# Order of the first loads, fills and first group of an attention and expert kernel, and the place of pair 0's residual and norm in its last group

## The chip, the cores and the metric

One Trainium2 chip, eight cores, the same program on each, every core with its own 4 of the 32 batch entries; the cores exchange nothing. The metric is the time of one execution in device microseconds, that of the slowest core. A core has TensorE (PE), VectorE (DVE), ScalarE (ACT), GpSimd (POOL) and SyncE (SP). Each takes its instructions in the written order, and waits on semaphores where the program says so.

## The reference

x and c are 32 x 64 x 256 (batch, channels, positions), all float32.

```python
x = x + tanh(g_xattn) * xattn(layernorm(x), ctx)      # norm over the 256 positions
x = x + tanh(g_ffn) * ffn(layernorm(x))

def xattn(x, c):                       # 8 heads of 8 channels
    q, k, v = split_heads(Wq x + bq), split_heads(Wk c + bk), split_heads(Wv c + bv)
    q, k = rotary(q), rotary(k)        # t*cos + swapped(t)*sin
    p = softmax(q @ k.T / sqrt(8))     # 256 x 256 per batch entry and head
    return Wo (p @ v) + bo

def ffn(x):                            # rows are channels, 256 wide; 8 experts, hidden 176
    s = x @ Wg.T; top-2 experts, w = softmax of their two scores
    return sum_e w_e * (silu(x @ W1[e].T) * (x @ W2[e].T)) @ W3[e].T
```

## The kernel before

A core holds its 4 batch entries as 2 pairs; a pair is one tile of 128 rows (2 entries x 64 channels) by 256 positions. `xt` and `ct` are x and the context, `wp` five 128 x 128 projection matrices (k, k swapped, q, q swapped, v), `tab` the rotary tables and biases, `cst` the selector masks `sel`, an identity and an index row, `gts` the two gates, `wo` the output matrix.

Start. x is normed: VectorE's statistics and moments (`norm_stats`, `norm_moments`), GpSimd's root (`inverse_root`), VectorE's `norm_x`. `project_k(p)`, `project_q(p, ., r)` and `project_v(p)` fill PSUM. Pair 0 is rotated by VectorE (`rotate`; its k remainder by GpSimd, semaphore `k_rest`), pair 1 by ScalarE's `copy_rope(i)` and GpSimd's `rotate(i)`. Before that, fills: kM with zeros and a quarter with ones, sel_r (into which `copy_sel(g)` copies the masks), vE, mpl.

Attention. The 16 heads of a pair make 4 groups of 4 heads, 8 groups in all. For group n TensorE stacks k and q with the selectors (`stack_k`, `stack_q`); ScalarE copies q (`copy_q`) and masks k for heads 0 and 1, VectorE's `mask_k` does heads 2 and 3. For each head h, `score(n, h)` makes a PSUM bank of scores, and VectorE's `row_max(n, h)` their negated row maxima. `add_max(n)` adds the four maxima to the stacked q as more rows of the contraction, `copy_qm(n)` copies the result, `score_t(n, h)` makes the transposed, shifted scores, ScalarE's `expo(n, h)` their exponentials, and `weigh(n, s)` multiplies them with vE, which also holds columns of ones for the sums. Two groups make a region r; VectorE's `normalise(r, k)`, k = 0 to 3, transposes, divides by the sums and transposes back. Both score banks and both transposed banks are used in turn: score(n, h) waits for the row maximum two before it, score_t for the exponential two before it.

Experts. Four regions done, `project_out(p)` (needs normalise(2p + 1, 3)), VectorE's `residual(p)`, `residual_stats(p)`, GpSimd's root, `norm_x1(p)`, `turn_x2(p)` (transpose), ScalarE's `copy_x2(p)` and VectorE's `split_x2(p)` give the input of `up(p, c, kind)`: 6 matmuls each for a fourth of the hidden units; kind 1 of c = 0 also gives the router's scores (`choose`, `route`). Then `tanh`, `glu_u`, `glu_v`, `turn_h`, `round_h`, `split_h` and `down`. Pair 1's residual follows among pair 0's expert work. The expert weights come through four buffers `w_raw`, which GpSimd splits in two parts (`split_up`, `split_down`); its queue is: fills, root 0, k remainder, root 1, rotate(0), rotate(1), residuals, 8 split_up, split_down(0), root of pair 0's second norm, two split_down, root of pair 1's, split_down(3).

The order on every engine is written out by hand. `last` is group 7. The lines that the rows name: L261 warm matmuls, L266 project, L279 project_v, L299 and L308 stack_k and stack_q, L320 score, L330 add_max, L342 score_t, L357 weigh, L365 project_out, L371 turn_x2, L567 copy_sel, L583 copy_v, L718 norm_x, L771 row_max, L786 the multiply of normalise, L795 residual, L806 norm_x1, L957 and L959 the root, L982 and L984 split_up, L989 and L991 split_down, L999 the fill of vE.

## Time and profile before

| | |
|---|---|
| three timed runs | 90.97, 91.02, 90.97 us, median 90.97 |
| profiled execution | 90.66 us |
| its span on the slowest core, core 4 | 88.5 us |
| spans of the eight cores | 86.3 to 88.5 us |
| outside the span | 2.16 us |
| loads before the expert weights | 10 DMAs, all on SP's queue |

The rows further down are from this one execution, of core 4 where no other core is named.
### The profile page before, as it was taken

Reading aid. Unit: us, or ns where it says so; the run is one execution under the profiler, and the core shown is the slowest. Engines: PE = TensorE matmul, PEld = TensorE weight load, DVE = VectorE, ACT = ScalarE, POOL = GpSimd, SP = SyncE. Lnnn points to the kernel's source line nnn. Section 1 sums busy time; section 2 is a strip of 40 time slices with the busy share of each in tenths; the row PEclk is TensorE's granted clock in tenths of the full one; section 3 lists DMA queues with packets and bytes.
Section 4 is the critical chain, followed back from the end, with each engine's and each line's share of the span. In section 5 each row is a group of like instructions: output and inputs, shape, how many; then the busy total and the mean of one; then the engine's idle time right before and its main releaser. Section 6 shows DMA issues by size and latency. Waiting matters only on the chain.

```text
span 88.5 us, 1623 instructions; the slowest of 8 cores (86.3 to 88.5 us)
## 1 busy us (share of the span) xinstructions
PE 75.7 (86%) x536; PEld 59.8 (68%) x537; DVE 65.9 (74%) x154; ACT 46.6 (53%) x101; POOL 46.1 (52%) x55
## 2 busy tenths in 40 slices
PE   4920799656998999999999996699999999999980
PEld 1400689535977776767676553497798999999970
DVE  5427988578678979999999958439999868759430
ACT  6590294491487979776979565332324341034400
POOL 7519258769999999999960039940019300000000
PEclk9996558997599999999999999999999999999999
DMA  0989992000014665455450000000000000001001
GB/s 24 157 211 264 275 310 85 0 0 0 0 15 148 163 171 144 122 120 140 150 158 0 0 0 0 7 0 0 0 0 0 0 7 0 0 0 59 0 0 59
DMA packets 3463, 6.17 MB, mean 70 GB/s; under 512 B 640, under 2 KB 1664, under 8 KB 3456
## 3 DMA queue, kind: packets, MB, share of 16 engines
q1 hardware_dynamic: 3456, 6.08, 25.4%
q8 instruction: 4, 0.07, 0.4%
q14 instruction: 3, 0.02, 0.1%
HBM read 5.82 MB, written 0.26 MB: 69 GB/s over the span
## 4 chain that ended last, share of the span: by engine, by line
PE 68%; DVE 17%; DMA 4%; issue 4%; ACT 2%; POOL 1%; SPq 1%; DVEq 0%; ACTq 0%; POOLq 0%
PE s_bank L320 9%; PE s_bank L379 9%; PE stk_bank L379 9%; PE pv_bank L357 8%; PE st_bank L342 7%; DVE mpl L771 6%; PE pv_bank L426 4%; PE aux L426 4%; DMA xt<-in_x_dram 4%; DVE kM L763 3%; PE st_bank L266 3%; PE st_bank L416 3%; DVE xn L718 2%; PE aux L266 2%; PE stk_bank L330 2%
## 5 line engine op out<-in xcount | busy, mean ns | idle before, releaser
L771 DVE TENSOR_REDUCE mpl<-s_bank 128x2 fp32r<-128x512 f32 x32 | 21.3, 687 | 4.0 <-PE s_bank L320 3.2
L608 ACT ACTIVATE probs<-st_bank 128x512 f32<-128x512 f32 x32 | 18.8, 592 | 5.3 <-PE st_bank L342 5.1
L320 PE MATMUL s_bank<-kM,qS 128*128 128x256 f32 x64 | 14.7, 315 | 3.0 <-DVE mpl L771 2.1
L342 PE MATMUL st_bank<-qM,kM 128*128 128x256 f32 x64 | 14.3, 310 | 0.1
L984 POOL TENSOR_TENSOR wup_lo<-w_raw,wup_hi 128x704 fp32r<-128x704 f32 (+1 forms) x8 | 13.7, 1713 | 0.7
L320 PEld LDWEIGHTS s_bank<-kM,qS 128*128 128x128 f32 x64 | 10.3, 199 | 5.1 <-issue 3.6
L342 PEld LDWEIGHTS st_bank<-qM,kM 128*128 128x128 f32 x64 | 9.8, 193 | 5.6 <-issue 3.1
L957 POOL TENSOR_SCALAR veps<-mv 128x1 f32<-128x1 f32 x4 | 1.0, 242 | 18.0 <-DVE mv L802 14.1
L357 PE MATMUL pv_bank<-probs,vE 128*32 128x256 f32 x128 | 10.0, 390 | 0.0
L763 DVE CAST kM<-stk_bank 24x256 fp32r<-24x256 f32 x16 | 6.8, 425 | 1.1 <-ACT qS L589 0.6
L991 POOL TENSOR_TENSOR wdn_lo<-w_raw,wdn_hi 128x704 fp32r<-128x704 f32 x4 | 6.9, 1718 | 0.3
L633 ACT ACTIVATE hT_hi<-st_bank 128x512 fp32r<-128x512 f32 (+1 forms) x6 | 3.4, 563 | 7.0 <-PE st_bank L416 6.9
L266 PE MATMUL st_bank<-xn,wp 128*128 128x256 f32 x8 | 3.2, 522 | 4.2 <-DVE xn L718 4.2
L595 ACT ACTIVATE kM<-stk_bank 24x256 fp32r<-24x256 f32 x16 | 5.9, 368 | 1.4 <-PE stk_bank L299 1.2
L982 POOL TENSOR_SCALAR wup_hi<-w_raw 128x704 fp32r<-128x704 f32 (+1 forms) x8 | 6.3, 786 | 0.0
L266 PEld LDWEIGHTS st_bank<-xn,wp 128*128 128x128 f32 x8 | 1.8, 256 | 4.9 <-issue 4.7
L867 DVE TENSOR_TENSOR hT_lo<-st_bank,hT_hi 128x512 fp32r<-128x512 f32 (+1 forms) x6 | 3.8, 640 | 1.2 <-ACT hT_hi L633 1.2
L602 ACT ACTIVATE qM<-stk_bank 128x256 fp32r<-128x256 f32 x8 | 3.1, 384 | 3.0 <-PE stk_bank L330 2.9
L567 ACT ACTIVATE sel_r<-cst 32x512 fp32r<-32x512 f32 x4 | 2.5, 627 | 3.9 <-DMA cst<-in_table_c_dram 3.9
L626 ACT ACTIVATE rot_a<-s_bank 128x352 f32<-128x352 f32 x4 | 1.9, 464 | 4.5 <-PE s_bank L379 4.5
L357 PEld LDWEIGHTS pv_bank<-probs,vE 128*32 128x32 f32 x128 | 2.6, 108 | 2.3 <-issue 0.4
L379 PE MATMUL stk_bank<-wup_hi,xT_hi 128*128 128x352 f32 x16 | 4.2, 342 | 0.0
(123 smaller groups left out, 182.1 us busy)
## 6 DMA issues: line engine op xcount, KB each, us to landing
w_raw<-in_w_up_dram SPq DMA_DIRECT2D x6, 352.0 KB, 3.9
w_raw<-in_w_down_dram SPq DMA_DIRECT2D x4, 352.0 KB, 3.1
w_raw<-in_w_up_dram SPq DMA_DIRECT2D x2, 356.0 KB, 7.3
cst<-in_table_c_dram SPq DMA_DIRECT2D x1, 324.0 KB, 6.5
tab<-in_table_a_dram SPq DMA_DIRECT2D x1, 258.5 KB, 5.2
ct<-in_ctx_dram SPq DMA_DIRECT2D x2, 128.0 KB, 3.8
xt<-in_x_dram SPq DMA_DIRECT2D x2, 128.0 KB, 4.5
out_dram<-res SPq DMA_DIRECT2D x2, 128.0 KB, 1.7
```

Of the source, the lines that this page charges most:

```text
L266: pe.matmul(to[:, r * T:(r + 1) * T], wp[:, 2 * i + r, :], src, start=True, stop=True).then_inc(done, 1)
L320: mm = pe.matmul(s_bank[h % 2][:, t * T:(t + 1) * T], qS[:, n % KBUF, t * P:(t + 1) * P], kM[:, n % KBUF, h, :], start=True, stop=True)
L342: mm = pe.matmul(st_bank[h % 2][:, s * T:(s + 1) * T], kM[:, n % KBUF, h, s * P:(s + 1) * P], qM[:, n % 2, :], start=True, stop=True)
L357: mm = pe.matmul(pv_bank[Q * j:Q * j + Q, 0:T], vE[:, p, s, g * GH + j, :], probs[:, n % 2, j, s, :], start=first, stop=last_one)
L379: mm = pe.matmul(to, a[i](k), b[j](k), start=(first and n == 0 and k == 0), stop=(last and n == 2 and k == KD - 1))
L426: mm = pe.matmul(y_bank[p][:, 0:T], a[:, j % HBUF, i * P:(i + 1) * P], w[:, b0 + i, :], start=(b0 + i == 0 and m == 0), stop=(b0 + i == FC ...
L608: nc.scalar.activation(probs[:, n % 2, h, :, :].rearrange("p s t -> p (s t)"), st_bank[h % 2][:], ACT.Exp, scale=SCALE).then_inc(exp_done, 1)
L763: nc.vector.tensor_copy(kM[rows, n % KBUF, j, :], k_stack(n)[rows]).then_inc(k_masked_v, 1)
L771: nc.vector.tensor_reduce(mpl[:, n % 2, :, Q * h + MROW], s_bank[h % 2][:].rearrange("p (t s) -> p t s", t=TC), AX.X, ALU.max, negate=True ...
L982: nc.gpsimd.tensor_scalar(up_piece(wup_hi, i), load_raw(i), 1.0, 0.0, ALU.mult, ALU.add).then_inc(up_rounded, 1)
L984: nc.gpsimd.tensor_tensor(up_piece(wup_lo, i), load_raw(i), up_piece(wup_hi, i).bitcast(F32), ALU.subtract).then_inc(up_split, 1)
L991: nc.gpsimd.tensor_tensor(dn_piece(wdn_lo, i), load_raw(UP_LOADS + i), dn_piece(wdn_hi, i).bitcast(F32), ALU.subtract).then_inc(dn_split, 1)
```

## The change

SP's queue issues x of pair 0 first; c of both pairs and the second part of wp move to ScalarE's queue, ahead of its table load. VectorE fills mpl before the statistics of pair 0 and takes the statistics of pair 1 out of the rotation; its mask of group 0 and the first two row maxima come before norm_x(1). GpSimd fills vE before the root of pair 0 and writes vE's ones after the k remainder. ScalarE copies two selectors before the first masks and two behind the masks of group 1, and the gates' tanh after them. On TensorE the bias product (`project_bv`, now into st_bank[1]) and project_q(1) move behind scores of group 0; the wait for the gates moves from score(0, 1) to score_t(0, 1).

In the last two groups normalise(1, 3) moves from group 7 into group 6, project_out(0) from behind score(7, 3) to behind score(7, 1), residual(0) and its statistics between row maxima 1 and 2 of group 7, norm_x1(0) ahead of normalise(2, .), turn_x2(0) ahead of score_t(7, 0), and the first products of `up` are placed between the last weighs. ScalarE's copy_x2(0) comes before the exponentials of group 7, and exp_gate(0) and tanh(0) before the last of them. No computation is added or removed.

```diff
...
 def _(sp):
-    sp.dma_start(ct[:, 0, :], c_d[0]).then_inc(c_in[0], 16)
+    sp.dma_start(xt[:, 0, :], x_d[0]).then_inc(x_in[0], 16)
     sp.dma_start(wp[:, 0:2, :], w_proj[:, 0:2, :]).then_inc(wp_in[0], 16)
-    sp.dma_start(xt[:, 0, :], x_d[0]).then_inc(x_in[0], 16)
-    sp.dma_start(wp[:, 2:5, :], w_proj[:, 2:5, :]).then_inc(wp_in[1], 16)
     sp.dma_start(tab[:], table_a).then_inc(tab_in, 16)
     sp.dma_start(xt[:, 1, :], x_d[1]).then_inc(x_in[1], 16)
-    sp.dma_start(ct[:, 1, :], c_d[1]).then_inc(c_in[1], 16)
     sp.dma_start(cst[:], table_c).then_inc(cst_in, 16)
...
+    def project_bv(to):
...
+        pe.wait_ge(small_in, 32)
+        for b in range(2):
+            mm = pe.matmul(to[b * C:(b + 1) * C, 0:1], wo[:, 0:C], wo[:, C:C + 1], start=True, stop=True)
+        mm.then_inc(bv_projected, 1)
...
             pe.wait_ge(rope_copied, 4)
+        if n == 0 and h == 1:
+            pe.wait_ge(gates_ready, 1)
         if 4 * n + h >= 2:
...
-    pe.wait_ge(small_in, 32)
-    for b in range(2):
-        mm = pe.matmul(s_bank[1][b * C:(b + 1) * C, 0:1], wo[:, 0:C], wo[:, C:C + 1], start=True, stop=True)
-    mm.then_inc(bv_projected, 1)
     stack_k(0)
     stack_q(0)
-    project_q(1, st_bank[0], 0)
     score(0, 0)
-    pe.wait_ge(gates_ready, 1)
     score(0, 1)
-    project_q(1, st_bank[0], 1)
     stack_k(1)
     stack_q(1)
-    pe.wait_ge(rope_copied, 2)
...
+    project_bv(st_bank[1])
     score(0, 2)
     score(0, 3)
+    for r in range(2):
+        project_q(1, st_bank[0], r)
     score(1, 0)
+    pe.wait_ge(rope_copied, 2)
     score(1, 1)
...
     score(last, 1)
+    project_out(0)
     weigh(last - 3, 1)
...
     score(last, 3)
-    project_out(0)
     score_t(last - 1, 2)
...
     weigh(last - 2, 1)
+    turn_x2(0)
     score_t(last, 0)
     score_t(last, 1)
+    up(0, 0, 1)
     weigh(last - 1, 0)
-    turn_x2(0)
     score_t(last, 2)
+    up(0, 0, 0)
     weigh(last - 1, 1)
     score_t(last, 3)
-    up(0, 0, 1)
-    up(0, 0, 0)
+    up(0, 1, 0)
     weigh(last, 0)
     weigh(last, 1)
-    up(0, 1, 0)
     up(0, 1, 1)
...
+    act.dma_start(ct[:, 0, :], c_d[0]).then_inc(c_in[0], 16)
+    act.dma_start(wp[:, 2:5, :], w_proj[:, 2:5, :]).then_inc(wp_in[1], 16)
+    act.dma_start(ct[:, 1, :], c_d[1]).then_inc(c_in[1], 16)
     act.wait_ge(pool_consts, 1)
...
     act.wait_ge(sel_zeroed, 1)
-    for g in range(GPP):
+    for g in range(2):
         copy_sel(g)
-    act.wait_ge(small_in, 32)
-    nc.scalar.activation(tg[:], gts[:], ACT.Tanh).then_inc(tanh_g, 1)
-    copy_rope(0)
     act.wait_ge(k_ones, 1)
...
     copy_q(0)
-    copy_rope(1)
+    copy_rope(0)
     copy_q(1)
...
         mask_k(1, j)
+    act.wait_ge(small_in, 32)
+    nc.scalar.activation(tg[:], gts[:], ACT.Tanh).then_inc(tanh_g, 1)
+    for g in range(2, GPP):
+        copy_sel(g)
+    copy_rope(1)
     for p in range(PAIRS):
...
     expo(last - 1, 3)
+    copy_x2(0)
     expo(last, 0)
     expo(last, 1)
-    copy_x2(0)
     expo(last, 2)
-    expo(last, 3)
...
     tanh(0)
+    expo(last, 3)
     tanh(1)
...
         hi(0, 3)
-        norm_stats(1)
         products(1, 0)
         products(1, 1)
-        norm_moments(1)
         add(1, 6)
...
         nc.vector.memset(kM[:, i].bitcast(F32), 0.0).then_inc(k_zeroed, 1)
+    nc.vector.memset(mpl[:].bitcast(F32), 0.0).then_inc(m_zeroed, 1)
     norm_stats(0)
...
     rotate()
-    norm_x(1)
-    nc.vector.memset(mpl[:].bitcast(F32), 0.0).then_inc(m_zeroed, 1)
+    mask_k(0)
+    norm_stats(1)
+    norm_moments(1)
     dve.wait_ge(cst_in, 16)
     nc.vector.tensor_copy(ident_r[:], ident).then_inc(ident_ready, 1)
+    row_max(0, 0)
+    row_max(0, 1)
+    norm_x(1)
+    row_max(0, 2)
+    row_max(0, 3)
+    mask_k(1)
     dve.wait_ge(tanh_g, 1)
     dve.wait_ge(bv_projected, 1)
-    nc.vector.tensor_scalar(tgo[:], s_bank[1][:, 0:1], bias[4], tg[:, 0:1], ALU.add, ALU.mult)
+    nc.vector.tensor_scalar(tgo[:], st_bank[1][:, 0:1], bias[4], tg[:, 0:1], ALU.add, ALU.mult)
     nc.vector.tensor_scalar(tgh[:], tg[:, 1:2], 0.5, None, ALU.mult).then_inc(gates_ready, 1)
-    mask_k(0)
-    for n in range(GROUPS):
+    for n in range(1, GROUPS):
         r = n // SLOTS - 2
         row_max(n, 0)
-        if r >= 0 and n % SLOTS == 1:
+        if r == 0 and n % SLOTS == 1:
             normalise(r, 3)
         row_max(n, 1)
-        if n == 0:
-            mask_k(1)
         if r >= 0 and n % SLOTS == 0:
             normalise(r, 0)
+        if n == GROUPS - 1:
+            residual(0)
+            residual_stats(0)
         row_max(n, 2)
...
             normalise(r, 2)
+            if r == 1:
+                normalise(r, 3)
         row_max(n, 3)
-        if n and n < GROUPS - 1:
+        if n < GROUPS - 1:
             mask_k(n + 1)
-    residual(0)
-    residual_stats(0)
-    for k in range(4):
-        normalise(REGIONS - 2, k)
     norm_x1(0)
+    normalise(REGIONS - 2, 0)
+    normalise(REGIONS - 2, 1)
     split_x2(0)
+    normalise(REGIONS - 2, 2)
+    normalise(REGIONS - 2, 3)
     choose(0)
...
     glu_u(0)
+    glu_v(0)
     for k in range(4):
...
-    glu_v(0)
     glu_u(1)
...
     pool.wait_ge(pool_consts, 1)
+    nc.gpsimd.memset(vE[:], 0.0).then_inc(v_zeroed, 1)
     inverse_root(0, ln1, root1, mv, veps, rstd)
-    nc.gpsimd.memset(vE[:], 0.0).then_inc(v_zeroed, 1)
...
+    pool.wait_ge(rope[0], 4)
+    nc.gpsimd.tensor_tensor(kq_lo[:, 0, 0, :], rot_a[:, 0, 0, :], kq_hi[:, 0, 0, :].bitcast(F32),
+                            ALU.subtract).then_inc(k_rest, 1)
     pool.wait_ge(v_zeroed, 1)
...
-    pool.wait_ge(rope[0], 4)
-    nc.gpsimd.tensor_tensor(kq_lo[:, 0, 0, :], rot_a[:, 0, 0, :], kq_hi[:, 0, 0, :].bitcast(F32),
-                            ALU.subtract).then_inc(k_rest, 1)
     pool.wait_ge(tab_in, 16)
...
```

## Rows read from the trace of the kernel before

**Rows 1.** The page: busy time of each engine.

```profile
PE 75.7 (86%) x536; PEld 59.8 (68%) x537; DVE 65.9 (74%) x154; ACT 46.6 (53%) x101; POOL 46.1 (52%) x55
```

**Rows 2.** Spans and granted clocks of two of the eight cores.

```profile
core 2: 86.3 us, clock 0.980
...
core 4: 88.5 us, clock 0.942
```

**Rows 3.** Timeline, core 4, start: start us, us, engine line operation [idle before].

```profile
3.71 1.16 PE L266 MATMUL st_bank<-ct,wp 128*128 128x256 f32 x4
...
7.21 1.80 POOL L999 MEMSET vE<- 128x2048 f32 x1
...
7.29 1.86 DVE L718 TENSOR_SCALAR xn<-xt,mv,rstd 128x256 f32<-128x256 f32 x1 [1.09 <-POOL rstd L959]
...
10.55 2.58 ACT L567 ACTIVATE sel_r<-cst 32x512 fp32r<-32x512 f32 x4 [3.85 <-DMA cst<-in_table_c_dram]
...
11.14 1.91 PE L266 MATMUL aux<-ct,wp 128*128 128x256 f32 x4
...
12.85 1.65 PE L279 MATMUL pv_bank<-wp,ct 128*128 128x128 f32 x8
...
13.51 0.41 DVE L718 TENSOR_SCALAR xn<-xt,mv,rstd 128x256 f32<-128x256 f32 x1
...
14.64 0.39 PE L299 MATMUL stk_bank<-kq_hi,sel_r 128*128 128x256 f32 x1
...
16.57 0.71 PE L320 MATMUL s_bank<-kM,qS 128*128 128x256 f32 x4 [0.76 <-ACT qS L589]
...
20.72 1.36 PE L320 MATMUL s_bank<-kM,qS 128*128 128x256 f32 x4 [1.73 <-DVE mpl L771]
...
22.71 0.78 POOL L982 TENSOR_SCALAR wup_hi<-w_raw 128x712 fp32r<-128x712 f32 x1
...
23.08 0.63 PE L342 MATMUL st_bank<-qM,kM 128*128 128x256 f32 x2
```

**Rows 4.** Stretches of core 4: busy us by engine, granted clock, DMA share, GB/s.

```profile
2.50:5.00 2.50, 2.50 (x9) 1.08 (x7) 0.77 (x1) 1.68 (x2) 0.95 (x1) 1.00 0.93 145
...
10.00:12.50 2.50, 2.50 (x8) 1.96 (x7) 2.14 (x7) 1.88 (x3) 0.73 (x1) 0.50 0.98 287
...
22.50:23.00 0.50, 0.50 (x2) 0.41 (x3) 0.31 (x1) 0.32 (x1) 0.50 (x2) 0.50 0.00 0
```

**Rows 5.** Timeline, core 4: one multiply at 37 us, then the end stage.

```profile
37.18 1.00 DVE L786 TENSOR_TENSOR oT<-oT,rden 128x128 f32<-128x128 f32 x1
...
51.01 0.47 DVE L795 SCALAR_TENSOR_TENSOR x<-aux,tg,xres 128x256 f32<-128x256 f32 x1
...
51.88 0.44 PE L330 MATMUL stk_bank<-ident_r,mpl 128*128 128x128 f32 x2
...
54.08 1.75 POOL L991 TENSOR_TENSOR wdn_lo<-w_raw,wdn_hi 128x704 fp32r<-128x704 f32 x1
...
54.70 1.28 DVE L806 TENSOR_SCALAR xn<-x,mv,rstd 128x256 f32<-128x256 f32 x1
...
56.03 0.44 PE L371 MATMUL aux<-cst,xn 128*128 128x128 f32 x2 [1.56 <-DVE xn L806]
```

**Rows 6.** DMA issues: tile, queue, size, median us from issue to landing.

```profile
cst<-in_table_c_dram SPq DMA_DIRECT2D x1, 324.0 KB, 6.5
...
wp<-in_w_proj_dram SPq DMA_DIRECT2D x1, 192.0 KB, 4.8
...
wp<-in_w_proj_dram SPq DMA_DIRECT2D x1, 128.0 KB, 2.5
```

**Rows 7.** Timeline of core 0: project_k(0) at half clock.

```profile
3.94 2.08 PE L266 MATMUL st_bank<-ct,wp 128*128 128x256 f32 x4
```

**Rows 8.** Timeline of core 2: first score and first transposed score.

```profile
15.17 0.71 PE L320 MATMUL s_bank<-kM,qS 128*128 128x256 f32 x4 [0.75 <-ACT qS L589]
...
21.04 0.50 PE L342 MATMUL st_bank<-qM,kM 128*128 128x256 f32 x2
```

## Prediction

> **What bounds the kernel now.** I read the page first. TensorE is busy 86% of an 88.5 us span, VectorE 74% [rows 1], so on average nothing is free; what a reordering is worth has to be read stage by stage. Next the spans of the cores: the slowest took 88.5 us at a mean granted clock of 0.942, the fastest 86.3 us at 0.980 [rows 2]. The same program, 2.2 us apart. Then the chain of waits in order of time and, beside it, the timeline up to the first transposed score. From about 58 us on the chain is TensorE almost without a break, and the change removes no work there. What can move lies in the first 23 us and around 50 to 60 us.
>
> In the start [rows 3] the reader is to see four things. First, the norm of pair 0 took 1.86 us where the same instruction for pair 1 took 0.41 us: it began at 7.29 us beside GpSimd's fill of vE, which ran from 7.21 to 9.01 us, and ended just after it. Second, TensorE had nothing from 4.9 us until that norm, and then ran the projections at a granted clock of 0.50, the 1.2 GHz level [rows 4]: 1.91 us for project_k(1) and 1.65 us for project_v, against 1.16 us for the four matmul records of project_k(0) at 3.71 us, at the 2.4 GHz level. The first stacking could start only at 14.64 us. Third, ScalarE waited 3.85 us for the table cst and copied all four selectors (2.58 us) before anything else. Fourth, the first score ran at 16.57 us, and the first transposed score, where the steady pattern of the groups starts, at 23.08 us.
>
> In the end stage [rows 5] VectorE's residual and norm of pair 0 come after the last row maximum; norm_x1(0) began at 54.70 us beside GpSimd's 1.75 us split and ended 0.15 us after it; turn_x2(0) waited for it and TensorE stood 1.56 us.
>
> **The change, part by part.** The sum is made on core 4's execution: 90.66 us, span 88.5 us, 2.16 us outside it. The median of the three timed runs is 90.97 us, 0.31 us higher.
>
> *First norm.* x of pair 0 becomes the first load of SP's queue, and c of pair 0 the first of ScalarE's. Before, the load in second place landed at 1.16 + 2.5 = 3.7 us [rows 6]; for the first place I take 3.5. VectorE's added fill of mpl (0.48 us, moved up) ends at 3.92 us, statistics and moments take 0.43 + 0.18, so they are ready at 4.6. GpSimd now fills vE before it waits for them: 1.64 + 1.81 + 1.80 = 5.25 us. Then 0.22 + 0.57 us for the root with its gaps, 6.2 us, and the norm, with no GpSimd work beside it, 0.41: ready at 6.65 us instead of 9.15.
>
> *First loads.* The two halves of wp and the two c now come by two queues. Before, the fourth load, wp's second part, was issued at 2.10 us and took 4.8, so it landed at 6.9; the eighth, cst, 4.00 + 6.5 = 10.5 [rows 6]. From 2.5 us on the DMA engines were over 0.9 busy [rows 4], so a second queue gives no bandwidth; what changes is who shares it. wp's first half, which landed at 3.7 us as the second load, is now one of the second pair, and wp's second part of 192 KB runs beside it: bounds 3.7 and 6.9, the second and fourth places. I take 5.6, near the third (5.5). cst is still eighth in bytes: 10 to 10.5 us.
> A rule weighed against this part: the Trainium skill (DMA: Bandwidth & Descriptors, Queues, rings and completion order) says that each DMA engine takes the queues with work in turn, a packet at a time, and its rules for authors say that spreading loads over queues gives no bandwidth. The busy share agrees; by it wp's first half lands near the fourth place, 1.3 us later than I take.
> On ScalarE three DMA issues of about 0.45 us each go ahead of the table load (1.28 us): its fill of ones ends near 8 instead of 6.7 us. It then waited for cst until 10.55 us anyway, which hides it.
>
> *Projections.* TensorE: project_k(0) from 5.6 us. A core that ran it at half clock took 2.08 us [rows 7]. So, slow: 7.7 us, the warm matmul 8.1, project_q(0) 2.04 to 10.15. Core 4 did five microseconds of projections at 0.50 before its clock rose; here this work begins 3.7 us earlier and I count the last two steps at full clock, about 1.0 + 0.95 us: 12.1. stack_k(0) 0.45: 12.55, two masks 0.77, copy_q(0) 0.39 with gaps: first score at 13.8 us, 2.8 us earlier. Other bounds: at half clock throughout, 10.15 + 1.91 + 1.65, first score 15.3 (1.3 us earlier); at full clock throughout, the selector of cst (10.5 + 0.64 us) and VectorE's rotation of q (about 11.2) decide, first score 12.6 (4.0 us earlier). VectorE's rotation starts when tab, the fifth load as before, lands at 7.8 and loses the statistics of pair 1 that lay in it; it is hidden in the slow case.
>
> *First group.* ScalarE's queue decides now. From 13.75: copy_rope(0) 0.83; copy_q(1) waits for stack_q(1), which is behind two scores, 16.05; masks 0.77; tanh 0.20; selectors 2 and 3 1.28; copy_rope(1) 0.83; copy_v 0.79; copy_qm(0) 0.39: about 20.4, and the first transposed score at 20.5 against 23.08. Gain so far 2.6 us. VectorE is not later: two row maxima, norm_x(1), two row maxima (4 x 0.69 + 0.41), mask_k(1) 0.88 and the gates end near 18.7. norm_x(1) may stand beside GpSimd's rotation and wait for one operation of it, 0.73 us at most. The 0.28 us of project_bv and the moved project_q(1) (0.59 x 2) fill waits of TensorE for row maxima.
>
> *Clock after the start.* TensorE stood 1.73 us before 20.72 us, and its clock was 0.50 from 20.9 to 24.2 us [rows 3, 4]. Core 2 has the same wait and kept 1.00: from first score to first transposed score 5.87 us against 6.51 [rows 3, 8], and up to the first weigh 1.1 us less. The new order leaves waits of 1.0 to 1.3 us there. I count 0.4 of that 1.1 us (bounds 0 and 1.1).
>
> *Middle.* The groups work as before, but GpSimd begins its weight splits only about as early as before (22.71 us [rows 3]; rotation(1) ends near 22), while the groups are 3 us earlier. So the multiply of normalise(1, .) falls beside it; that of region 0 took 1.00 us there instead of 0.29 [rows 5]. Cost 0.4 us (0 to 1.4). GpSimd is free for the root of pair 0 near 45.5 us, needed near 48: hidden by 2.5 us.
>
> *Last groups*, in the old times. normalise(1, 3) (0.43) moves ahead of the last maximum of group 6, residual and statistics of pair 0 (0.47 + 0.43 + 0.18) between maxima 1 and 2 of group 7. So add_max(7) goes from 51.88 to about 52.65 us, TensorE waits 0.5 us. But moments are ready at 51.2, the root at 52.3, and norm_x1(0) runs at 52.6, beside the short first half of a split (0.78 us), ending at 53.4. turn_x2(0) then stands ready when weigh(5, 1) ends at 53.9; the split of x2 is ready at 55.4, 0.6 us after TensorE has done the two scores behind it. up(0,0,1), weigh, score, up, weigh, score, up(0,1,0), two weighs and up(0,1,1) follow without a gap and end at 62.0 against 62.7. Gain 0.7 us; the bounds are the removed wait less nothing, 1.4, and a loss of 0.4 (rival 3).
>
> Sum: -2.6 - 0.4 + 0.4 - 0.7 = -3.3 us: 87.4 us against the profiled 90.66, 87.7 against the median. I forecast 87.5.
>
> **Rivals.**
> 1. *The clock stays up.* TensorE's first long wait shrinks from over 4 us to some 2, and it never drops in the projections. Cst then decides the start: 1.2 us more, and the 0.7 us left of the clock term. 87.5 - 1.5 = 86.0 us. Against it: the slowest of eight cores counts, and only two kept the clock.
> 2. *wp's first half lands in fourth place*, at 6.9 us, and every projection slides by 1.3 us: 88.8 us. For it: the busy engines. Against it: small first loads had landed one by one.
> 3. *The norm is locked again.* If norm_x1(0) comes over 0.8 us after the root, GpSimd is in its 1.75 us half and the norm ends at 55.1, not 53.4; turn_x2(0) is 1.3 us late, with ScalarE's copy_x2 ahead of expo(7, .). The end loses 0.3 to 0.4 instead of gaining 0.7: 88.6 us. The margin is 0.5 us, and row maxima that come later use it up.
> That is the rule of the Trainium skill (SBUF — State Buffer, Who interferes with whom): VectorE in a two-port form and GpSimd take one pair of ports for a whole instruction, and who comes second waits. Both long norms agree, 1.86 and 1.28 us.
> 4. *Slower: the new queue starves SP's.* If the three loads of ScalarE's queue and x go first and wp's first half lands with the late ones, every microsecond after 5.6 us is paid in full. From a landing at 9.1 us on the change loses; at cst's 10.5 us it gives 87.5 + 4.9 = 92.4 us. Against it: wp's second part, 192 KB and in fourth place, took 4.8 us from its issue, and the eighth load 6.5 [rows 6].
> 5. *It does nothing*: the projections run at half clock to the end and the last groups give nothing, with a locked norm_x(1): -1.3 + 0.2 + 0.4 + 0.4, about 90.7 us.
>
> **How the numbers follow.** Forecast 0.52 (own range 86.6 to 88.4), rival 1 0.18, rival 2 0.12, rival 3 0.10, rival 4 0.05, rival 5 0.03. The range 85.7 to 89.5 holds the forecast, rivals 2 and 3 and most of rival 1. About 0.2% is what a measurement here can tell from no change. Faster by more: 0.92; within: 0.02; slower: 0.06.
>
> **What would show it.** The norm of pair 0 0.41 us long and ended before 7 us; project_k(0) at 5 to 6 us; first score at 12.6 to 14; first transposed score at 19 to 20.6; no wait of TensorE over 0.8 us before turn_x2(0); norm_x1(0) under 0.9 us. It is wrong if stack_k(0) starts after 14 us, if project_k(0) starts after 7, or if the gain of the start is gone by the second group because GpSimd or ScalarE became the last to arrive.

## The result and the profile after

The changed kernel takes 86.15 us (median of four runs, 85.55 to 86.79) against 90.97 us: a ratio of 0.949 with an interval of 0.941 to 0.958. A later set of six runs gave 85.93 us against 90.98 us, 0.936 (0.931 to 0.941). All ratios here are to the kernel before, with 95% intervals. They leave out executions in which one die ran slower than the other, while the medians are over all of a kernel's runs: the 0.936 rests on the three fastest of its six, and the medians of all give 0.944. The forecast was 87.5 us, a gain of 3.5 us; it measured 4.8 us.

The profiled execution took 86.23 us, its span 84.1 us, 2.1 us outside it. First the spans of the cores: unlike before [rows 2] they fall into two groups.

```profile
core: us from the first to the last instruction, mean granted TensorE clock
core 0: 82.3 us, clock 1.000
core 1: 82.3 us, clock 1.000
core 2: 82.2 us, clock 1.000
core 3: 84.1 us, clock 0.980
core 4: 82.5 us, clock 1.000
core 5: 82.3 us, clock 1.000
core 6: 83.9 us, clock 0.980
core 7: 82.7 us, clock 1.000
```

Six cores stand at 82.2 to 82.7 us with the full clock; cores 3 and 6, at 0.980, are 1.8 and 1.6 us longer than the 82.3 us in the middle of the six, and they set the time. Next the page's busy times of core 3, to be held against [rows 1].

```profile
span 84.1 us, 1623 instructions; the slowest of 8 cores (82.2 to 84.1 us)
PE 75.4 (90%) x537; PEld 58.4 (70%) x537; DVE 65.9 (78%) x154; ACT 46.2 (55%) x101; POOL 45.7 (54%) x55
PE 64%; DVE 20%; DMA 8%; issue 3%; SPq 1%; ACT 0%; DVEq 0%
```

The same work lies in a span 4.4 us shorter. The last line is the chain that ended last; its 8% of DMA is one landing, that of tab, and the start below shows what it releases. The lines have moved a little: L263 is project, L722 norm_x, L729 the first step of the rotation, L303 stack_k, L324 score, L348 score_t, L788 the multiply of normalise, L808 norm_x1, L334 add_max, L377 turn_x2 and L385 up. These are rows of the timeline of core 3, to be held against [rows 3] and, from 48.47 us on, against [rows 5].

```profile
3.73 0.37 DVE L714 BATCH_NORM_STATS2 stats<-xt 128x6 f32<-128x256 f32 x1
4.33 2.08 PE L263 MATMUL st_bank<-ct,wp 128*128 128x256 f32 x4 [0.41 <-DMA wp<-in_w_proj_dram]
6.20 0.42 DVE L722 TENSOR_SCALAR xn<-xt,mv,rstd 128x256 f32<-128x256 f32 x1 [1.89 <-POOL rstd L970]
6.76 1.10 PE L263 MATMUL st_bank<-xn,wp 128*128 128x256 f32 x4
8.23 0.48 DVE L729 SCALAR_TENSOR_TENSOR rot_a<-st_bank,tab 128x256 f32<-128x256 f32 x1 [1.62 <-DMA tab<-in_table_a_dram]
9.65 1.28 ACT L567 ACTIVATE sel_r<-cst 32x512 fp32r<-32x512 f32 x2 [2.74 <-DMA cst<-in_table_c_dram]
10.76 0.38 PE L303 MATMUL stk_bank<-kq_hi,sel_r 128*128 128x256 f32 x1 [0.28 <-POOL kq_lo L1013]
12.93 0.73 PE L324 MATMUL s_bank<-kM,qS 128*128 128x256 f32 x4 [0.56 <-ACT qS L589]
19.24 0.50 PE L348 MATMUL st_bank<-qM,kM 128*128 128x256 f32 x2
48.47 0.89 DVE L808 TENSOR_SCALAR xn<-x,mv,rstd 128x256 f32<-128x256 f32 x1
48.61 0.44 PE L334 MATMUL stk_bank<-ident_r,mpl 128*128 128x128 f32 x2 [0.36 <-DVE mpl L773]
51.21 0.60 PE L385 MATMUL s_bank<-wup_hi,xT_hi 128*128 128x360 f32 x2 [0.46 <-DVE xT_lo L814]
```

The norm of pair 0 no longer stands beside GpSimd's fill (0.42 us, not 1.86) and begins at 6.20. The first stacking starts at 10.76 us instead of 14.64: VectorE had waited 1.62 us for tab, rotated, and GpSimd's remainder released it. The first score is at 12.93 instead of 16.57, the first transposed score at 19.24 instead of 23.08. turn_x2(0), at 49.84 us, follows without a wait. From before's core 4 to after's core 3, in three stages: up to the first transposed score -3.84 us; from there to add_max(7), which is at 48.61 instead of 51.88, +0.57; from add_max(7) to the end -1.13. Together -4.4 us.

What makes core 3 slower than core 0 is seen in two views. The first is TensorE's clock in short windows of core 3 (the window and its length, then the busy time of each engine, then the granted clock, the DMA share and GB/s).

```profile
10.00:12.00 2.00, 1.38 (x9) 0.78 (x7) 1.87 (x6) 1.53 (x4) 0.86 (x3) 1.00 0.98 289
12.00:13.00 1.00, 0.44 (x2) 0.26 (x2) 0.94 (x3) 0.69 (x3) 0.00 (x0) 1.00 0.92 349
13.00:14.00 1.00, 1.00 (x7) 1.00 (x8) 0.94 (x4) 0.66 (x2) 0.23 (x2) 0.75 0.19 76
14.00:15.00 1.00, 1.00 (x8) 0.76 (x8) 1.00 (x3) 0.45 (x2) 1.00 (x2) 0.50 0.00 0
15.00:16.00 1.00, 1.00 (x5) 1.00 (x6) 0.82 (x2) 0.93 (x4) 0.99 (x2) 0.50 0.00 0
16.00:17.00 1.00, 1.00 (x4) 0.80 (x4) 0.97 (x3) 0.97 (x2) 0.84 (x2) 0.55 0.00 0
```

After three microseconds with 1.8 us of matmuls (waits for the rotation, the masks and copy_q(0)) the clock fell to 0.50, the 1.2 GHz level, for three more; core 0 stood too before its first score, 0.81 us for copy_q(0), and kept 1.00. The first scores of the two began within 0.04 us of each other (12.93 and 12.97), the first transposed score came 0.50 us later in core 3 (19.24 and 18.74). The second view is VectorE's multiply of region 1 and GpSimd's split beside it, first of core 3, then of core 0.

```profile
40.32 0.78 POOL L993 TENSOR_SCALAR wup_hi<-w_raw 128x704 fp32r<-128x704 f32 x1
41.18 1.69 POOL L995 TENSOR_TENSOR wup_lo<-w_raw,wup_hi 128x704 fp32r<-128x704 f32 x1
41.74 1.28 DVE L788 TENSOR_TENSOR oT<-oT,rden 128x128 f32<-128x128 f32 x1
```

```profile
40.85 0.29 DVE L788 TENSOR_TENSOR oT<-oT,rden 128x128 f32<-128x128 f32 x1
41.08 1.70 POOL L995 TENSOR_TENSOR wup_lo<-w_raw,wup_hi 128x704 fp32r<-128x704 f32 x1
```

In core 0 the multiply begins 0.23 us before GpSimd's long half and takes 0.29 us. In core 3, whose groups are later while its GpSimd is nearly in the same place, it begins 0.56 us after that half has begun and takes 1.28 us, ending 0.15 us after it. I call a VectorE instruction that lasts so until GpSimd's is over locked. Half a microsecond of lateness has become a whole one more. The multiply of region 0, near 33 us, had already cost 0.78 us in core 3 and 0.41 in core 0. The two multiplies together are 1.36 us, and that is what core 3 loses to core 0 (1.38 us) between the first transposed score and add_max(7), which core 0 reached at 46.73 us.

### The profile page after: what moved, and what is told of

It is laid out like the page before. It is cut to its first block, busy times and chain, and to the rows that moved or that the text cites. A ratio compares the mean times of both kernels' runs of the same rounds, so it can differ in the third digit from the quotient of the medians.

```text
span 84.1 us, 1623 instructions; the slowest of 8 cores (82.2 to 84.1 us)
## 1 busy us (share of the span) xinstructions
PE 75.4 (90%) x537; PEld 58.4 (70%) x537; DVE 65.9 (78%) x154; ACT 46.2 (55%) x101; POOL 45.7 (54%) x55
## 4 chain that ended last, share of the span: by engine, by line
PE 64%; DVE 20%; DMA 8%; issue 3%; SPq 1%; ACT 0%; DVEq 0%
PE s_bank L385 10%; PE stk_bank L385 9%; PE pv_bank L363 9%; PE s_bank L324 8%; PE st_bank L348 8%; DMA tab<-in_table_a_dram 8%; DVE mpl L773 8%; PE pv_bank L432 5%; PE aux L432 5%; DVE kM L765 3%; PE st_bank L422 3%; PE stk_bank L312 2%; PE stk_bank L303 2%; PE stk_bank L334 2%; DVE oT L788 2%
## 5 line engine op out<-in xcount | busy, mean ns | idle before, releaser
L324 PE MATMUL s_bank<-kM,qS 128*128 128x256 f32 x64 | 13.9, 309 | 1.5 <-DVE mpl L773 0.9
L348 PE MATMUL st_bank<-qM,kM 128*128 128x256 f32 x64 | 14.2, 308 | 0.1
L348 PEld LDWEIGHTS st_bank<-qM,kM 128*128 128x128 f32 x64 | 9.6, 189 | 5.5 <-issue 3.8
L324 PEld LDWEIGHTS s_bank<-kM,qS 128*128 128x128 f32 x64 | 10.0, 197 | 2.8 <-issue 1.8
L385 PE MATMUL s_bank<-wup_hi,xT_hi 128*128 128x352 f32 (+1 forms) x16 | 4.2, 342 | 0.5 <-DVE xT_lo L814 0.5
L258 PE MATMUL s_bank<-zeros_b 128*128 128x512 bf16 x7 | 3.4, 625 | 1.2 <-DVE zeros_b L876 1.2
L385 PE MATMUL stk_bank<-wup_hi,xT_hi 128*128 128x352 f32 x16 | 4.2, 341 | 0.0
L334 PE MATMUL stk_bank<-ident_r,mpl 128*128 128x128 f32 x16 | 3.0, 268 | 1.2 <-DVE mpl L773 1.2
```

The lines of the kernel that those rows point to most:

```text
L324: mm = pe.matmul(s_bank[h % 2][:, t * T:(t + 1) * T], qS[:, n % KBUF, t * P:(t + 1) * P], kM[:, n % KBUF, h, :], start=True, stop=True)
L348: mm = pe.matmul(st_bank[h % 2][:, s * T:(s + 1) * T], kM[:, n % KBUF, h, s * P:(s + 1) * P], qM[:, n % 2, :], start=True, stop=True)
L385: mm = pe.matmul(to, a[i](k), b[j](k), start=(first and n == 0 and k == 0), stop=(last and n == 2 and k == KD - 1))
```

## The experiments

All kernels but those that say otherwise are the changed kernel with one thing undone or added.

### The two ends of the change apart

The start alone: the changed kernel, with the order of the last groups and of the first expert products as before.

```diff
 # VectorE, group 7 and after
-if n == GROUPS - 1:
-    residual(0)
-    residual_stats(0)
...
+residual(0)
+residual_stats(0)
+for k in range(4):
+    normalise(REGIONS - 2, k)
 norm_x1(0)
 # TensorE
-turn_x2(0)
 score_t(last, 0)
...
 weigh(last - 1, 0)
+turn_x2(0)
```

> The start of the changed kernel (loads, fills, first group on all engines) with the last two groups as before. Theory: the start carries most of the gain, the first transposed score comes 3.8 us earlier and little of it is given back, so 87.3 us (86.9 to 87.8), and the old order of the last groups keeps its wait of about 1.6 us before turn_x2(0). Rival: the two parts need each other, because the gain of the start ends in a wait for the second norm; then 88.5 us or more.

Measured: 87.67 us (86.89 to 88.77), ratio 0.962 (0.952 to 0.973). The end alone is the kernel before with the changed order of the last groups (the diffs are cut to their main lines):

```diff
 # the kernel before, VectorE, group 7
+if n == GROUPS - 1:
+    residual(0)
+    residual_stats(0)
 row_max(n, 2)
 # TensorE
 weigh(last - 2, 1)
+turn_x2(0)
 score_t(last, 0)
```

> The start as before, the last two groups in the new order. Theory: the removed wait before turn_x2(0) is worth 0.7 to 1.1 us by itself, so 90.0 us (89.7 to 90.4). Rival A: nothing, the residual between the row maxima gives it all back, 91.0 us. Rival B: norm_x1(0) is locked behind GpSimd's long split, 91.3 us.

Measured: 89.99 us (89.69 to 90.31), ratio 0.990 (0.987 to 0.994). So 3.4 us come from the start and 0.9 us from the end. Their sum, 4.3 us, lies 0.3 us under the whole in the first set of runs and 1.5 us under it in the second; the intervals of the two parts are 1.9 and 0.7 us wide, and how much of that is real stays open. One possible reason shows in core 5, one of the two slowest, of the start alone: its turn_x2(0), and the windows behind it.

```profile
50.78 0.44 PE L377 MATMUL aux<-cst,xn 128*128 128x128 f32 x2 [1.57 <-DVE xn L809]
```

```profile
50.00:51.00 1.00, 0.22 (x3) 0.23 (x3) 0.72 (x1) 0.00 (x0) 1.00 (x2) 1.00 0.00 0
51.00:52.00 1.00, 1.00 (x12) 0.45 (x10) 0.33 (x1) 0.75 (x2) 0.92 (x2) 0.61 0.00 0
52.00:53.00 1.00, 1.00 (x10) 0.53 (x3) 0.09 (x1) 0.17 (x1) 1.00 (x1) 0.50 0.00 0
53.00:54.00 1.00, 1.00 (x6) 1.00 (x5) 0.00 (x0) 0.60 (x1) 0.15 (x1) 0.50 0.08 16
54.00:55.00 1.00, 1.00 (x6) 1.00 (x5) 0.03 (x1) 0.00 (x0) 0.00 (x0) 0.68 0.00 0
```

The wait is the one of before [rows 5], and behind it the clock was 0.50 for about three microseconds. Core 0 had the same wait, kept 1.00 and took 83.3 us against core 5's 84.7. Over the five executions 19 of the 40 spans had a mean clock under 0.99, with 84.7 us in the median against 83.1 of the others. So a wait of TensorE costs its length, and in some cores over a microsecond more behind it.

### The pieces of the start

The kernel before, with GpSimd's fill of vE ahead of the root:

```diff
+nc.gpsimd.memset(vE[:], 0.0).then_inc(v_zeroed, 1)
 inverse_root(0, ln1, root1, mv, veps, rstd)
-nc.gpsimd.memset(vE[:], 0.0).then_inc(v_zeroed, 1)
```

> The kernel before with one edit: GpSimd fills vE ahead of the root of pair 0. Theory (lock): the norm of pair 0 takes 0.41 instead of 1.86 us, the projections start 1.4 us earlier and the slow cores, where TensorE is last at the first stacking, gain most of it: 89.6 us (89.2 to 90.3). Rival (loads): cst and the four selectors then decide, the gain is under 0.5 us, 90.6 us.

Measured: 90.50 us, 0.993 (0.988 to 0.998). The norm is 0.41 us long and starts at 6.72 to 7.21 us. In the median of the eight cores it is ready at 7.45 us instead of 8.75, and the first transposed score comes at 20.6 us instead of 22.6. In the time there is 0.6 us, and as much in the median of all the cores' spans (87.0 us against 87.6): most of the 2 us is given back later. How, shows in core 7, the slowest: it reached that score at 20.61 us, had the clock at 0.50 from 21 to 24 us, a multiply of region 0 of 1.63 us and a second fall after 55 us. The lock was gone, as the theory has it, but the time is near the rival's 90.6 us. The rival's reason shows in core 7 too: ScalarE copied the four selectors from 10.01 to 12.60 us, and TensorE stood 1.44 us before the first score for copy_q(0) behind them.

The reverse, the changed kernel with the fill behind the root, as before:

```diff
-nc.gpsimd.memset(vE[:], 0.0).then_inc(v_zeroed, 1)
 inverse_root(0, ln1, root1, mv, veps, rstd)
+nc.gpsimd.memset(vE[:], 0.0).then_inc(v_zeroed, 1)
```

> The changed kernel with one edit undone: vE is filled after the root of pair 0, so the norm runs beside the fill and takes about 1.9 us. Theory: it ends near 7.3 instead of 6.6 us, but VectorE waits for tab until 7.6 to 8.2 us and project_k(1) for c until 8.4 us, so nearly all is hidden, 86.3 us (86.0 to 86.7). Rival: the lock is the gain of the start, and 1.4 us come back, 87.6 us.

Measured: 85.42 us in the median of 85.36, 85.39, 85.45 and 91.54, ratio 0.941 (0.933 to 0.950): no slower than the change itself. These are the norm and the first step of the rotation in its core 0.

```profile
5.32 1.80 POOL L1010 MEMSET vE<- 128x2048 f32 x1
5.40 1.86 DVE L722 TENSOR_SCALAR xn<-xt,mv,rstd 128x256 f32<-128x256 f32 x1 [1.09 <-POOL rstd L970]
7.88 0.48 DVE L729 SCALAR_TENSOR_TENSOR rot_a<-st_bank,tab 128x256 f32<-128x256 f32 x1 [0.61 <-DMA tab<-in_table_a_dram]
```

The norm is locked for its full 1.86 us and still done at 7.26 us, because x is the first load and the root runs 0.8 us earlier. VectorE waits for tab behind it all the same. With the new loads the first norm isn't on the path. And no multiply of this kernel near 41 us was longer than 0.29 us in any core of the profile.

Both at once, the old loads and the late fill, leave the reordered first group and end:

```diff
 # SP's queue
-sp.dma_start(xt[:, 0, :], x_d[0])
+sp.dma_start(ct[:, 0, :], c_d[0])
 sp.dma_start(wp[:, 0:2, :], w_proj[:, 0:2, :])
+sp.dma_start(xt[:, 0, :], x_d[0])
+sp.dma_start(wp[:, 2:5, :], w_proj[:, 2:5, :])
...
 # ScalarE's queue
-act.dma_start(ct[:, 0, :], c_d[0])
-act.dma_start(wp[:, 2:5, :], w_proj[:, 2:5, :])
-act.dma_start(ct[:, 1, :], c_d[1])
 # GpSimd: the fill of vE behind the root
```

> The changed kernel with two parts undone: all loads on SP's queue in the old order, and vE filled after the root. What stays of the start is the order of work on ScalarE, VectorE and TensorE. Theory: the norm of pair 0 again ends at 8.5 to 9.2 us, TensorE's projections at half clock are last at the first stacking (14.2 to 14.6 us), so the first transposed score comes at 21.8 to 22.4 us and only the last groups' gain and a little more is left, 89.5 us (88.9 to 90.0). Rival: the order of the first group by itself is the gain, 87 us or less.

Measured: 89.55 us in the median of four, 87.91 to 90.53, too spread for an interval. In core 3 of the profiled execution, the fastest of the four, the norm began at 7.32 us and took 1.86; project_q(0) started at 9.33 after a wait of 4.16 us, and the clock was 0.50 from 8 to 14 us. The old loads with the new fill order are the last piece (the same edit without its last line):

> The changed kernel with the loads as before (all on SP, c first), the fill of vE still ahead of the root. Theory: with an unlocked norm the root is ready near 7.0 us and the norm ends at 7.3 to 7.6 us; cst lands as before; first transposed score 0.3 to 0.8 us later than in the changed kernel, 86.7 us (86.3 to 87.3). Rival: the second queue is the gain, 88 us or more.

Measured: 87.72 us (85.90 to 88.32), 0.963 (0.932 to 0.995). The interval holds both theories, so what the loads are worth beside the fill order, between nothing and some 3 us, isn't settled. In its profile, of the 85.90 us execution, the norm of cores 0 and 3 ended before tab had landed, and VectorE waited 0.59 and 0.70 us; in core 2 it ended at 7.91 us and nothing was left of that wait. Together they say this. With the new order of the first group and the end, the new loads bring the norm to where VectorE waits for tab anyway, and so does the early fill in two of the three cores read; with neither the kernel is at 89.6 us; and the early fill without the new order is at 90.5. Neither the fill nor the order carries the gain of the start alone. The new loads alone, with the old order and the late fill, were not run.

### The end: the place of the norm

norm_x1(0) behind the four steps of normalise(2, .), as before, everything else as changed:

```diff
-norm_x1(0)
-normalise(REGIONS - 2, 0)
-normalise(REGIONS - 2, 1)
+for k in range(4):
+    normalise(REGIONS - 2, k)
+norm_x1(0)
 split_x2(0)
-normalise(REGIONS - 2, 2)
-normalise(REGIONS - 2, 3)
```

> The changed kernel with norm_x1(0) and split_x2(0) behind all four steps of normalise(2, .) on VectorE, as before; all else as changed. Theory: turn_x2(0) waits 2 us for the norm, with the exponentials of group 7 behind it, 87.8 us (87.2 to 88.4), and some cores lose clock after that wait. Rival: the end is bound by the exponentials anyway, 86.4 us or less.

Measured: 89.88 us (89.57 to 91.39), 0.984 (0.972 to 0.997), 2 us worse than expected. Core 1 of it, the norm, the transpose that waits for it, and the windows behind (the profiled execution is the slowest of the five, 91.39 us):

```profile
49.83 0.38 DVE L808 TENSOR_SCALAR xn<-x,mv,rstd 128x256 f32<-128x256 f32 x1
50.27 0.44 PE L377 MATMUL aux<-cst,xn 128*128 128x128 f32 x2 [2.06 <-DVE xn L808]
```

```profile
51.00:52.00 1.00, 0.74 (x3) 0.44 (x3) 0.42 (x1) 1.00 (x3) 0.86 (x1) 0.50 0.06 16
52.00:53.00 1.00, 1.00 (x4) 1.00 (x4) 0.00 (x0) 0.10 (x1) 0.00 (x0) 0.50 0.00 0
```

The norm wasn't locked, 0.38 us; it was simply late, and TensorE stood 2.06 us with turn_x2(0) at the head of its queue and the transposed scores of group 7 queued behind it. The place of norm_x1(0) is worth more than the 0.9 us of the whole end: moving turn_x2(0) up on TensorE without moving the norm up on VectorE costs 3.2 us by the two ratios (0.984 less 0.949, of 90.97 us; the interval of the first is 2.3 us wide). The wait explains 2.1 of them. Behind it the clock was 0.50 in all eight cores of the profile, and of the 40 spans of the five executions 38 had a mean clock under 0.99. With the 1.6 us between the cores with the lower clock and the others in the start-alone kernel (84.7 less 83.1) this fits the rest. It isn't shown apart: there is no run with the wait and without the fall.

### The two slow cores

GpSimd waits with its last split of the up weights until the multiplies of region 1 are done, and does the first split of the down weights behind the root of pair 0's second norm:

```diff
 for i in range(UP_LOADS):
+    if i == UP_LOADS - 1:
+        pool.wait_ge(norm_steps, 7)
     split_up(i)
-split_down(0)
 inverse_root(0, ln2, root2, mv2, veps2, rstd2)
-for i in (1, 2):
+for i in (0, 1, 2):
     split_down(i)
```

> The changed kernel, where GpSimd waits for the multiply of normalise(1, 2) before the last split of the up weights, and does the first split of the down weights after the root of pair 0's second norm. Theory (lock): in the changed kernel's slowest cores that multiply took 1.28 us beside GpSimd's split and in the others 0.29 us; without it no core loses that microsecond, so the spans of the eight cores come together and the slowest is 1 us shorter: 85.2 us (84.8 to 85.6). Rival: the slowest cores are slow by their clock alone, 86.1 us.

Measured: 85.80 us (85.63 to 85.82), 0.941 (0.929 to 0.952). The multiply of region 1 took 0.29 us in all eight cores; GpSimd stood 1.01 us for them in core 0. The slowest span was 83.7 instead of 84.1 us, that of a core whose first transposed score came as late as 19.68 us at a recorded clock of 1.00. The lock is gone, but the wait doesn't cure what made a core late. The 85.2 us of the theory were not reached.

Then the gap ahead of it. Two warm matmuls, which write zeros into a free bank, go where TensorE stands before the first score; they were run beside the changed kernel itself.

```diff
 stack_k(0)
 stack_q(0)
+warm(2)
 score(0, 0)
```

> The changed kernel unchanged, in the same call as three variants, so that they can be set against it. Expected 86.1 us (85.6 to 86.6), ratio 0.946. Theory (two effects in few cores): one to three cores lose 1.4 to 1.8 us to the others, by a clock of 0.50 for about 3 us before the first transposed score and a multiply of normalise of about 1.3 us instead of 0.29 near 41 us. Rival: which cores these are is fixed, then they are cores 3 and 6 again.

> After, with two warm matmuls between stack_q(0) and score(0, 0), where TensorE otherwise stands for the masks (0.44 of 1 us busy from 12 to 13 us in core 3). Theory: in cores 3 and 6 the clock fell to 0.50 at 13.7 us because of that gap; with it filled no core shows 0.50 from 13 to 17 us, the first transposed score starts at 18.6 to 18.9 in every core, no multiply near 41 us is longer than 0.5 us, and the slowest span is 82.6 instead of 84.1: 85.0 us. Rival (the gap isn't the cause, or the two matmuls push the first score back by their own time, 0.3 us): 86.1 to 86.4 us, with the clock still falling in some core.

Measured: 85.93 us (84.86 to 86.46) and 85.00 us (84.65 to 87.01), ratios 0.936 (0.931 to 0.941) and 0.935 (0.930 to 0.939). In the repeat's profile the slow cores were 1, 2 and 4, not 3 and 6, with first transposed scores at 18.81 to 19.28 us and multiplies of 1.24 to 1.27 us: the place isn't fixed. With the warm matmuls no core of the profile fell before 80 us; the first transposed scores came at 18.49 to 19.17 us, where 18.6 to 18.9 was expected, and no multiply near 41 us was longer than 0.29 us. These are core 3's windows, to be held against the ones above.

```profile
12.00:13.00 1.00, 0.88 (x6) 0.42 (x6) 0.94 (x3) 0.87 (x4) 0.00 (x0) 1.00 0.79 299
13.00:14.00 1.00, 1.00 (x12) 0.82 (x10) 0.94 (x5) 0.50 (x3) 0.51 (x2) 1.00 0.17 65
14.00:15.00 1.00, 0.70 (x5) 0.51 (x4) 1.00 (x3) 0.95 (x4) 1.00 (x3) 1.00 0.00 0
15.00:16.00 1.00, 1.00 (x7) 0.82 (x6) 1.00 (x3) 0.95 (x3) 0.92 (x2) 1.00 0.00 0
```

The two ratios can't be told apart, and a faster kernel isn't shown by them (the medians, 85.93 and 85.00 us, differ by 0.9, but the runs overlap); what the cores show is clearer than the times. Every run lists eight spans with their clocks. Of the 80 spans of the changed kernel in its ten runs, 16 had a mean clock of 0.98 and 83.9 us in the median (83.0 to 84.6); the other 64 had 82.3 us (81.5 to 83.4). With the warm matmuls it was 1 of 48, so the gap before the first score does bring the fall. The three of the ten runs in which no core fell took 84.86, 85.01 and 85.55 us, the seven others 85.69 to 86.79.

The warm matmuls with the late fill, and with GpSimd's wait (the first split of the down weights in its old place):

> After, with the fill of vE behind the root as in the kernel before, and the two warm matmuls. With that fill order alone the time was 85.42 us and the clock fell in core 6 from 8 to 11 us, ahead of the place of the warm matmuls. Theory (the later fill delays GpSimd's splits enough that no multiply meets them, and the clock decides little): 85.2 us, spans 82.0 to 83.2, first transposed score 18.4 to 19.7. Rival (the warm matmuls delay the first score and nothing else): 85.7 us.

> After, with the two warm matmuls and with GpSimd's last up split waiting until the multiplies of region 1 are done. Theory (both effects of the slow cores gone): every span 82.2 to 82.9 us, no multiply over 0.5 us near 41 us, 84.9 us. Rival: the wait alone left 83.7 us in the slowest core, because its first transposed score came at 19.7 us for another reason than the clock; then 85.6 us, as with the wait alone (85.8).

Measured: 85.81 us (84.92 to 86.25), 0.939 (0.934 to 0.944), and 85.19 us (84.95 to 86.23), 0.937 (0.933 to 0.941). The first expectation missed: 8 of its 48 spans still had a clock under 0.99 (in core 6 the fall was from 8 to 12 us, ahead of the warm matmuls), and core 0 took 84.0 us at a recorded clock of 1.00 with a first transposed score at 20.59. But those eight had only 82.75 us in the median against 82.4 of the 40 others, and no multiply near 41 us was longer than 0.29 us in the profiled execution: as an estimate, a fall in the start without a lock costs about 0.4 us, a fall with the locks that follow it 1.6 (83.9 less 82.3). In the second no span of 48 had a clock under 0.99, but GpSimd, held up by 1.02 us, reached the root of pair 0 only at 46.83 us in core 0 (45.60 in the changed kernel's), and TensorE waited 0.31 us for norm_x1(0). The spans were 82.3 to 83.0 us, as expected, and nothing is won over the warm matmuls alone.

## Why the prediction was right, and by how much it missed

The direction and the range held; the forecast was 1.35 us too high. The term of the start was too small, and two terms of the middle were each about half of what they measured and cancelled, which was luck. By its steps:

- *First norm.* Predicted 6.65 us; 6.62 in core 3. The lock of before and its removal are as argued. But the late-fill kernel shows that by itself it was worth nothing once x came first. The prediction had the same cover in hand (rotation waiting for tab) and didn't use it for this term.
- *First loads.* x was there by 3.73 us in core 3 and 4.02 in core 0 instead of 3.5. wp's first half released project_k(0) at 4.10 to 6.13 us by core, in the middle at 5.0, where I took 5.6; rival 2 (fourth place, 6.9) occurred in no core of the profile. ScalarE's fill of ones ended at 6.9 us instead of the 8 I had, hidden as said. Rival 4 is out.
- *Projections: the step that failed.* I counted 6.5 us from the landing of wp's first half to the first stacking (5.6 to 12.1), with project_q(0) at 2.04 us and only the last two steps at full clock. Two cores of the profile, 0 and 7, ran project_k(0) and project_q(0) slowly, and even they needed 5.64 us (5.42 to 11.06) and 5.45 us (6.13 to 11.58): the steps overlap, and I had added up their whole durations. In the other six project_q(0) took 1.10 us, and in four of them, core 3 among them, the first stacking waited for GpSimd's remainder and not for the projections. There the chain ran over tab (landed at 8.23 in core 3), the rotation and GpSimd's remainder, to a stacking at 10.76; with 2.17 us to the first score instead of 1.7, that was at 12.93 instead of 13.8. This is near the full-clock bound of the prediction (12.6), where cst and the rotation were to decide. In core 3 two things came together, wp's half at 4.33 us instead of 5.6 and the faster project_q(0); no run separates them. The term was -2.6 us and measured -3.84. After the first score 6.31 us went by to the first transposed one where I had 6.7, even with three microseconds at 0.50.
- *Clock after the start.* Of eight cores of before six had fallen at the first transposed score; core 0 of before and core 0 of after in the same window show it:

```profile
21.00:24.00 3.00, 3.00 (x14) 2.91 (x15) 1.86 (x3) 0.98 (x2) 2.92 (x5) 0.50 0.00 0
...
21.00:24.00 3.00, 2.77 (x19) 2.32 (x19) 2.58 (x6) 2.50 (x7) 2.92 (x5) 1.00 0.02 5
```

  After the change no core fell there. But in two to three cores the fall moved ahead, to 13.3 to 18 us. Between the first transposed score and add_max(7) core 0 of after, without a fall, took 27.99 us and core 4 of before 28.80, although residual(0) and the steps of normalise had been moved in (0.77 us by the forecast) and the multiply of region 0 was 0.59 us shorter. By these numbers the clock gave about 1.0 us there, an estimate, where I had 0.4. That is near the upper bound, the 1.1 us read from core 2.
- *Middle.* The lock was foreseen at 0.4 us (0 to 1.4). For the multiply of region 1 it was all or nothing: 0.29 us or 1.24 to 1.28, and it came in all the cores whose clock had fallen and in none of the others of both profiled executions. That of region 0 lies between (0.31 to 0.78 us), and that of region 2 took 0.80 us in every core, beside a short half of a split. In core 3 the multiplies of regions 0 and 1 cost 0.77 us more than in core 4 of before (0.78 and 1.28 against 1.00 and 0.29), where I had 0.4. The three terms of the middle (clock -0.4, lock +0.4, later add_max(7) +0.77) make +0.77 us against +0.57 measured from the first transposed score to add_max(7); with the two measured sizes they make +0.54. The net came out nearly right because two misses cancel.
- *Last groups.* From add_max(7) on, -0.7 - 0.77 = -1.47 was implied, -1.13 measured. norm_x1(0) ran beside the short half of a split, 0.89 us (under 0.9 was asked); turn_x2(0) had no wait; up(0, 0, 1) waited 0.46 for the split of x2 where I had 0.6. Alone the end measured 0.9 us against the 0.7 forecast (0.5 to 1.2 by its interval). Rival 3 didn't occur, and the kernel with the norm behind normalise(2, .) shows what stood on it, 89.9 us.
- *GpSimd's slack.* I wrote 2.5 us before the root of pair 0. In core 3 it was 2.0, in core 0, whose groups are earlier, 0.29. The next microsecond won ahead of the groups would have to be won on GpSimd too.
- *Rival 1's own sum.* Its two terms, 1.2 and 0.7 us, make 1.9 and not the 1.5 that was taken off, so it stood for 85.6 us, not 86.0. Of it the clock kept its level through the projections in the profile, but fell later in cores 3 and 6. The measured 86.15 us lies between the forecast and this rival.

The sum of the misses is -1.24 us for the start, -0.2 for the middle and +0.34 for the end: -1.1 us, and -3.3 becomes -4.4. What I underrated is that a gain that closes TensorE's gaps can come twice: in six cores a projection whose shift was being summed also ran faster. The recorded clock is not the main part of the whole gain: spans of the kernel before with a mean clock of 1.00 had 87.0 us in the median (39 spans of 37 runs), those of the changed kernel above 0.99 had 82.3.

On the lock of the multiply, the trace first: 1.28 us beside GpSimd's two-input split and 0.29 just before it, for a multiply that reads two tiles. The Trainium skill (SBUF — State Buffer, Who interferes with whom) says that VectorE with two inputs in this memory contends with a GpSimd instruction that reads it, and that who issues first decides. The trace agrees, with the 0.56 and the -0.23 us above.

## What to carry to other kernels

Sum a reordering for the slowest core, but ask of each gap in TensorE that it opens or closes whether the clock falls behind it; a gap's price is its length plus, in some cores, the fall. Work in a queue that isn't on the path, here GpSimd's splits, keeps its own time: when the groups move, which of their short operations lands beside a long one changes, and here half a microsecond decided between 0.3 and 1.3. When one resource frees the first step, look for the second landing (here tab) before crediting the first: two fixes of one wait don't add.

## What was not expected of the hardware

- The recorded clock didn't tell the speed of the first projections. In core 0 of after the granted clock from 4 to 10 us is 1.00, and project_k(0) took 2.07 us, project_q(0) 1.84 and project_k(1) 1.03, the same four matmul records each. In core 3, at the same 1.00, project_q(0) took 1.10. It is plainest in core 0 of the kernel with the warm matmuls and the late fill, the one with its first transposed score at 20.59 us. These are its project_q(0), project_k(1) and project_v, and the window around them:

```profile
7.62 2.05 PE L263 MATMUL st_bank<-xn,wp 128*128 128x256 f32 x4 [0.61 <-DVE xn L723]
9.46 1.91 PE L263 MATMUL aux<-ct,wp 128*128 128x256 f32 x4
11.17 1.92 PE L276 MATMUL pv_bank<-wp,ct 128*128 128x128 f32 x8
```

```profile
7.50:13.00 5.50, 5.38 (x17) 4.69 (x18) 3.52 (x9) 1.26 (x2) 0.88 (x3) 1.00 0.89 294
```

  They are at least as long as those of before at 0.50 (2.04, 1.91 and 1.65 us), at a recorded 1.00. So in the first microseconds the durations are to be read, and a mean clock of 1.00 doesn't say that a core ran its start at full speed.
- Which cores fall changes from execution to execution of the same kernel, with the same order of work: 3 and 6 once, 1, 2 and 4 the other time. Their waits for the first loads differ (project_k(0) at 4.10 to 6.13 us), and with them the places of the gaps; that this decides which core falls isn't shown.
- In the ten runs of the changed kernel the two kinds of core hardly overlap: the shortest of the 16 spans with the lower clock is 83.0 us, the longest of the 64 others 83.4. A fall of three microseconds early in the kernel goes with the longer ones.
